# One step of a recurrent mixer in a further order of its instructions on four engines

## The edit

Instructions are moved; none is added, dropped or resized. On TensorE the centring product goes ahead of the first half of `value`; the gate and bonus products go ahead of P of level 1; the first half of `key` goes between the scores u0 and u1; `decay` goes ahead of P of level 3; `sums` goes ahead of z. VectorE picks y0 to y3 in one run after the decay's minimum, and takes the transposes of v, k and b and the tail products in a further order. ScalarE and GpSimd have their instructions in a further order too. The core of the diff:

```diff
             if Cs:
                 invert(3)
+            if A:
+                e.wait_ge(act.sem, act["A.exp_z"])
+                e.tensor_scalar(col(e1), col(e1), float(np.exp(-FLOOR)), None, ALU.min).then_inc(dve.sem, dve.step("A.min"))
             if Bs:
                 mask_scores("y", 0)
                 mask_scores("y", 1)
-            if A:
-                e.wait_ge(act.sem, act["A.exp_z"])
-                e.tensor_scalar(col(e1), col(e1), float(np.exp(-FLOOR)), None, ALU.min).then_inc(dve.sem, dve.step("A.min"))
-            if Bs:
                 mask_scores("y", 2)
+                mask_scores("y", 3)
+            if D:
+                e.wait_ge(base_sems[(turn - 1) % SETS], 16 * B)
+                e.wait_ge(pe.sem, pe["D.out"])
+                e.tensor_tensor(col(acc), col(BANK["out"]), col(base), ALU.add).then_inc(dve.sem, dve.step("D.acc"))
+            if Cs:
+                state_of(0)
...
                 e.transpose(chunks(out["kT"]), key_units(1, 3)).then_inc(dve.sem, dve.step("B.kT"))
                 e.transpose(chunks(out["bT"]), key_units(0, 3)).then_inc(dve.sem, dve.step("B.bT"))
-                mask_scores("y", 3)
-            if D:
-                e.wait_ge(base_sems[(turn - 1) % SETS], 16 * B)
-                e.wait_ge(pe.sem, pe["D.out"])
-                e.tensor_tensor(col(acc), col(BANK["out"]), col(base), ALU.add).then_inc(dve.sem, dve.step("D.acc"))
-            if Cs:
-                state_of(0)
-            if A:
+                mask_scores("y", 4)
...
                 e.wait_ge(act.sem, act["A.decayed"])
                 e.tensor_tensor(col(k2), col(k), col(tail), ALU.mult).then_inc(dve.sem, dve.step("A.k2"))
+            if Bs:
+                mask_scores("y", 5)
             if Cs:
                 state_of(1)
...
             if Cs:
                 part_of(1)
-            if A:
-                e.wait_ge(pe.sem, pe["A.gate1"])
-                e.activation(col(hid_gs[turn % SETS]), BANK["gate1"][:, 0:P], ACT.Tanh).then_inc(act.sem, act.step("A.hid_g"))
-                e.wait_ge(pe.sem, pe["A.low_wa"])
-                e.activation(hid_w[0:64, :], BANK["low_wa"][0:64, 0:P], ACT.Tanh).then_inc(act.sem, act.step("A.hid_w"))
-                e.activation(hid4[64:P, :], BANK["low_wa"][64:P, 0:P], ACT.Identity, bias=wt["cols"][64:P, TAIL:TAIL + 1]).then_inc(
-                    act.sem, act.step("A.hid_a"))
             if D:
                 e.wait_ge(dve.sem, dve["D.normed"])
                 for g in range(G):
                     e.activation(grp(mixed, g), grp(mixed, g), ACT.Identity, bias=wt["ln_b"][:, g:g + 1],
                                  scale=wt["ln_w"][:, g:g + 1]).then_inc(act.sem, act.step(f"D.affine{g}"))
             if A:
+                e.wait_ge(pe.sem, pe["A.low_wa"])
+                e.activation(hid_w[0:64, :], BANK["low_wa"][0:64, 0:P], ACT.Tanh).then_inc(act.sem, act.step("A.hid_w"))
+                e.activation(hid4[64:P, :], BANK["low_wa"][64:P, 0:P], ACT.Identity, bias=wt["cols"][64:P, TAIL:TAIL + 1]).then_inc(
+                    act.sem, act.step("A.hid_a"))
+                e.wait_ge(pe.sem, pe["A.gate1"])
+                e.activation(col(hid_gs[turn % SETS]), BANK["gate1"][:, 0:P], ACT.Tanh).then_inc(act.sem, act.step("A.hid_g"))
+            if Cs:
+                part_of(2)
+            if A:
                 e.wait_ge(pe.sem, pe["A.low_k"])
                 e.activation(hid4[0:32, :], BANK["low_k"][0:32, 0:P], ACT.Tanh).then_inc(act.sem, act.step("A.hid_kkk"))
                 e.activation(hid4[32:64, :], BANK["low_k"][32:64, 0:P], ACT.Identity, bias=wt["cols"][32:64, TAIL:TAIL + 1]).then_inc(
                     act.sem, act.step("A.hid_mk"))
-            if Cs:
-                part_of(2)
-            if A:
                 e.wait_ge(pe.sem, pe["A.decay"])
                 e.activation(col(e1), col(BANK["decay"]), ACT.Exp, scale=-1.0).then_inc(act.sem, act.step("A.exp_z"))
...
                 part_of(3)
             if A:
                 e.wait_ge(pe.sem, pe["A.low2"])
+                e.activation(col(sq), col(BANK["key"]), ACT.Square).then_inc(act.sem, act.step("A.sq"))
+                e.wait_ge(pe.sem, pe["A.low2"])
                 e.activation(col(tna), col(BANK["aaa"]), ACT.Tanh, scale=-0.5).then_inc(act.sem, act.step("A.tna"))
                 e.activation(col(tnma), col(BANK["ma"]), ACT.Tanh, scale=-0.5).then_inc(act.sem, act.step("A.tnma"))
                 e.activation(col(thmk), col(BANK["mk"]), ACT.Tanh, scale=0.5).then_inc(act.sem, act.step("A.thmk"))
-                e.wait_ge(pe.sem, pe["A.low2"])
-                e.activation(col(sq), col(BANK["key"]), ACT.Square).then_inc(act.sem, act.step("A.sq"))
...
                 for g in range(G):
                     mm = e.transpose(BANK["x"][:, g * P:(g + 1) * P], grp(xn_rows, g), wt["ident"][:, :])
                 mm.then_inc(pe.sem, pe.step("A.x"))
-            if Bs:
-                clear(e, "value")
-                e.wait_ge(dve.old, dve.ago("A.xf3"))
-                project(BANK["value"], wt["value"], C, lambda g: grp(xf[3], g), part_=(0, 2))
             if D:
                 clear(e, "centre")
                 e.wait_ge(act.old, act.ago("C.y1"))
                 e.matmul(BANK["centre"][:, :], wt["centre"][:, :], col(yTs[(turn - 1) % 2]), start=True, stop=True).then_inc(
                     pe.sem, pe.step("D.centre"))
+            if Bs:
+                clear(e, "value")
+                e.wait_ge(dve.old, dve.ago("A.xf3"))
+                project(BANK["value"], wt["value"], C, lambda g: grp(xf[3], g), part_=(0, 2))
             if Cs:
                 P_of(0)
             if A:
@@ -1191,8 +1187,6 @@
                         mm = e.matmul(BANK[f"delta{f}"][:, g * P:(g + 1) * P], wt["maa_w2"][head(f), g * P:(g + 1) * P],
                                       mix[head(f), :], start=True, stop=True)
                 mm.then_inc(pe.sem, pe.step("A.delta"))
-            if Cs:
-                P_of(1)
             if D:
                 clear(e, "gate")
                 project(BANK["gate"], wt["gate_w2"], 0, lambda g: col(hid_gs[(turn - 3) % SETS]), steps=1).then_inc(
@@ -1203,6 +1197,8 @@
                 for g in range(G):
                     mm = e.matmul(BANK["bonus"][:, g * P:(g + 1) * P], grp(bonus_ones, g), grp(rk, g), start=True, stop=True)
                 mm.then_inc(pe.sem, pe.step("B.bonus"))
+            if Cs:
+                P_of(1)
             if A:
                 low("gate1", 0)
                 low("low_wa", 1)
@@ -1210,14 +1206,17 @@
                 Q_of(1)
             if Bs:
                 score("u", 0)
+            if A:
+                clear(e, "key")
+                e.wait_ge(dve.sem, dve["A.xf2"])
+                project(BANK["key"], wt["key_w"], C, lambda g: grp(xf[2], g), again=True, part_=(0, 2))
+            if Bs:
                 score("u", 1)
                 score("u", 2)
             if Cs:
                 P_of(2)
             if A:
                 low("low_k", 2)
-                clear(e, "key")
-                project(BANK["key"], wt["key_w"], C, lambda g: grp(xf[2], g), again=True, part_=(0, 2))
             if Bs:
                 score("u", 3)
             if Cs:
@@ -1225,15 +1224,14 @@
             if A:
                 project(BANK["key"], wt["key_w"], C, lambda g: grp(xf[2], g), again=True, part_=(2, 4)).then_inc(
                     pe.sem, pe.step("A.key"))
-            if Cs:
-                P_of(3)
-            if A:
                 clear(e, "decay")
                 e.wait_ge(act.sem, act["A.hid_w"])
                 for g in range(G):
                     mm = e.matmul(BANK["decay"][:, g * P:(g + 1) * P], wt["decay_w2"][0:96, g * P:(g + 1) * P], hid_w[0:96, :],
                                   start=True, stop=True)
                 mm.then_inc(pe.sem, pe.step("A.decay"))
+            if Cs:
+                P_of(3)
             if Bs:
                 score("u", 4)
                 score("u", 5)
@@ -1251,13 +1249,13 @@
             if Bs:
                 score("y", 0)
                 score("y", 1)
-            if Cs:
-                z_of(0)
             if A:
                 clear(e, "sums")
                 e.wait_ge(act.sem, act["A.sq"])
                 e.matmul(BANK["sums"][:, :], wt["head_ones"][:, :], col(sq), start=True, stop=True).then_inc(
                     pe.sem, pe.step("A.sums"))
+            if Cs:
+                z_of(0)
             if Bs:
                 score("y", 2)
                 score("y", 3)
```

More of the change, by code:

```diff
@@ L545, in time_mix @@
             "A.lerp33 A.xf3 B.u2.0 B.u2.1 B.u2.2 B.u2.3 C.T2 C.I2 B.u3.0 B.u3.1 B.u3.2 B.u3.3 B.u4.0 B.u4.1 "
[3 rows of a table removed]
-            "B.y5.3 A.scan A.b A.k2 C.shrunk1 C.state1").split()
[3 rows of a table added]
+            "B.y5.0 B.y5.1 B.y5.2 B.y5.3 C.shrunk1 C.state1").split()
         ACT_STEPS = (
-            "A.carried A.x B.ek3 B.ek012 A.mix D.squares C.P0 B.v B.eq D.lnv D.rstd C.P1 A.hid_g A.hid_w A.hid_a "
```

(57 more changed lines are left out.)

## The program it belongs to

```python
xrg, xwa, xk, xv = x + (xprev - x) * (time_maa + deltas)      # four mixed inputs
r, k, v = xrg @ receptance.T, xk @ key_w.T, xv @ value.T
g  = tanh(xrg @ gate_w1.T) @ gate_w2.T
w  = -softplus(-(time_decay + tanh(xwa @ time_decay_w1.T) @ time_decay_w2.T)) - 0.5
kk = normalise_per_head(k + tanh(xk @ time_kkk_w1.T) @ time_kkk_w2.T)
a, ma, mk = sigmoid(low-rank products of xwa, xwa, xk)
k  = (k * ma + k * a * (1 - ma)) * exp(w * mk);  b = -kk * a
S  = S * exp(w) + (S @ kk) b^T + v k^T;  y = S @ r            # token after token, per head
out = (groupnorm(y) + bonus(r, k) * v) * g @ output.T
```

## The kernel as it stood

| what | value |
|---|---|
| median of 3 runs | 8180.78 us (8170.95 to 8197.32) |
| the profiled execution's own time, its span | 8203.1 us, 8201.3 us |
| TensorE products busy | 6520.2 us, 80% of the span |
| VectorE busy | 3749.2 us, 46% |
| ScalarE busy | 1930.0 us, 24% |
| GpSimd busy | 1517.6 us, 19% |
| mean granted TensorE clock | 0.863 of full speed |

### One profiled run, no edit

The page is one execution under the profiler, slowest core; times in us unless marked ns, Lnnn a source line. Parts: engine busy times, 40 slices in busy tenths (PEclk is TensorE's granted clock), DMA queues, the critical chain, the costliest instruction groups (busy, mean ns, idle before and its releaser), DMA issues. The chain is left out here.

```text
span 8201.3 us, 333398 instructions
## 1 busy us (share of the span) xinstructions
PE 6520.2 (80%) x155496; PEld 4946.8 (60%) x155496; DVE 3749.2 (46%) x8807; ACT 1930.0 (24%) x3488; POOL 1517.6 (19%) x1366
## 2 busy tenths in 40 slices
PE   5213888888888888888888888888876999999999
PEld 5212777777777777777777777777763444444444
DVE  3563656656566565655656666665651000000000
ACT  2001233323333322333233333333321111111110
POOL 0003212112121221212112121212212201221210
PEclk6555898888988888888888989888987999999999
DMA  4001000000000000000000000000002211112210
GB/s 146 23 0 39 11 14 13 11 16 12 14 13 13 14 12 15 11 14 13 12 15 12 14 13 14 13 12 15 12 11 82 73 63 46 59 56 68 73 63 11
DMA packets 130118, 233.33 MB, mean 28 GB/s; under 512 B 40065, under 2 KB 41345, under 8 KB 127745
## 3 DMA queue, kind: packets, MB, share of 16 engines
q1 hardware_dynamic: 111360, 161.73, 6.5%
q0 software_dynamic: 17408, 50.51, 1.9%
HBM read 161.44 MB, written 50.76 MB: 26 GB/s over the span
## 5 line engine op out<-in xcount | busy, mean ns | idle before, releaser
L658 DVE COPY_PREDICATED time_raw<-time_known,w_bank 128x96 f32<-128x96 int32 (+6 forms) x3072 | 829.5, 273 | 417.9 <-PE w_bank L1089 337.4
L1530 PE MATMUL moe_bank<-moe_hT,moe_w 128*128 128x512 f32 x2048 | 920.2, 592 | 6.3 <-DVE moe_hT L1457 6.3
L1542 PE MATMUL moe_bank<-moe_w,moe_hidden 128*128 128x512 f32 x2048 | 919.3, 592 | 0.0
L1465 DVE TENSOR_TENSOR moe_result<-moe_bank,moe_acc_rows 128x512 f32<-128x512 f32 x64 | 39.7, 682 | 1663.0 <-PE moe_bank L1542 1663.0
L1530 PEld LDWEIGHTS moe_bank<-moe_hT,moe_w 128*128 128x128 f32 x2048 | 388.5, 190 | 494.2 <-issue 486.0
L1542 PEld LDWEIGHTS moe_bank<-moe_w,moe_hidden 128*128 128x128 f32 x2048 | 389.1, 190 | 489.8 <-issue 488.1
L1146 PE MATMUL w_bank<-time_ys,time_state 32*32 32x32 f32 x8192 | 509.9, 213 | 92.9 <-issue 92.9
L1142 PE MATMUL w_bank<-time_turned_yb,time_corr 32*32 32x32 f32 x8192 | 503.9, 223 | 84.3 <-issue 84.3
L1142 PEld LDWEIGHTS w_bank<-time_turned_yb,time_corr 32*32 32x32 f32 x8192 | 466.1, 118 | 127.9 <-issue 127.9
L1482 ACT ACTIVATE moe_hidden<-moe_bank,moe_b 128x512 f32<-128x512 f32 x256 | 175.9, 687 | 1500.6 <-PE moe_bank L1530 1500.5
L1144 PE MATMUL w_bank<-time_turned_yk,time_vT 32*32 32x32 f32 x8192 | 501.4, 213 | 34.2 <-issue 33.5
(11 more groups left out here) (250 smaller groups left out, 12913.7 us busy)
## 6 DMA issues: line engine op xcount, KB each, us to landing
moe_w<-in_w SPq DMA_DIRECT2D x56, 1024.0 KB, 6.8
mid_xn<-a_xn SPq DMA_DIRECT2D x8, 2064.0 KB, 7.1
a_x<-in_x SPq DMA_DIRECT2D x8, 2048.0 KB, 9.7
time_xn_rows<-mid_xn SPq DMA_DIRECT2D x128, 128.0 KB, 2.7
time_base<-in_x SPq DMA_DIRECT2D x128, 128.0 KB, 3.0
mid_acc<-time_mixed SPq DMA_DIRECT2D x128, 128.0 KB, 2.3
moe_w<-in_w SPq DMA_DIRECT2D x2, 4096.0 KB, 24.7
moe_b<-in_b SPq DMA_DIRECT2D x8, 256.0 KB, 3.2
```

Source lines behind the costliest of these rows:

```text
L658: e.copy_predicated(by_raw[:, "uy".index(q), n0:n1, :, 0:8 * j + 8], known[:, "uy".index(q), :, :, mine].to_broadcast([P, n1 - n0, 2, 8 * ...
L1530: got = e.matmul(up[at % 4][:, :], w1[:, g * F + k * P:g * F + (k + 1) * P], hT[:, g * CAP + half * HALF:g * CAP + (half + 1) * HALF], sta ...
L1542: got = e.matmul(down[t][:, :], hidden[at % 4][:, t * P:(t + 1) * P], tile(w2, k), start=k == 0, stop=k == FC - 1)
```

## Timing with the edit

Run time went up by 2.2%.

| kernel | median | spread | runs |
|---|---|---|---|
| before | 8176.4 us | 8170.95 to 8197.32 | 4 |
| changed | 8359.1 us | 8355.28 to 8364.04 | 4 |

The ratio is 1.0219, with a 95% interval of 1.0200 to 1.0238: the changed kernel is slower by about 183 us. Its profiled execution took 8364.04 us and its span is 8362.3 us; TensorE's mean granted clock fell from 0.863 to 0.848.

What follows compares the result with a forecast made beforehand. TensorE was taken to bound the mixer's turn, VectorE only in one stretch up to `xf2`. The sum was 8180.78 + 221, about 8400 us, with lower clock and shorter issue stops as smaller opposing terms; range 8275 to 8500 us.

Steps and rivals of the forecast that it cites:

- TensorE cannot go on to u1 while `key` waits: TensorE after u0: it works in order, so with `key` ahead of u1 it can only wait for `xf2`.
- 3.45 us of hidden work a turn come after the wait, 221 us: TensorE's u1, u2 (2.16 us) and P of level 2 (1.29 us), formerly hidden, run after `xf2`: 64 x 3.45 = 221 us.
- About 1 us a turn of lower clock behind the wait, 64 us: TensorE after the idle stretch: it comes back slower, up to 1.5 us a turn, about 1 us on average.
- The two together, 285 us over the run: The `key` move's two costs: hidden work exposed, 3.45 us a turn, and lower clock, about 1 us a turn.
- 1 us a turn back from shorter issue stops, 64 us: Moved gate, bonus, `decay` and `sums` shorten TensorE's issue stops inside P and Q, 3.5 us a turn; 1 us back.
- the strongest way to a faster kernel: All 3.5 us of issue stops and 1.5 us of ScalarE waits and low clock go: about 8085 us; faster, chance 0.08.
- the bonus move gives little: Bonus ahead of P of level 1: its wait for the normalised output replaces the stop there, so little is gained.
- The run of y0 to y3, the late transposes, and the orders of ScalarE and GpSimd give almost nothing: These moves lie beside TensorE's chain and cost or give almost nothing.

## Review

### Why the prediction was right, and where its sizes were off

The main cause is the first half of `key` set ahead of u1. It reads `xf2`, which VectorE forms only after picking u0, taking level 1 of the inverse and mixing, 4.36 us in all. TensorE used to fill that time with u1, u2 and P of level 2; now it stands 290.2 us over the 64 turns, 4.5 us in each, and VectorE in turn stands waiting for u1, 5.54 us in the turn shown. With only `key` put back the kernel took 0.9919 of the time before; with only `key` moved it took 1.0295; and with `key` left in its new place but `xf2` formed earlier, so that the wait was 89.0 us, it took 0.9932. The whole change took 1.0219.

- *TensorE cannot go on to u1 while `key` waits.* This held: in a stretch of 4.50 us it ran no product and one weight load. The Trainium skill says, in TensorE: Matmul & The Clock Gate, Step-by-step: what each phase is for, that products stay in program order and that only weight loads are pulled ahead; the trace agrees on the products, with none in those 4.50 us. The one weight load is `key`'s own, begun 0.03 us before the stretch ends, so it shows no pulling ahead.
- *3.45 us of hidden work a turn come after the wait, 221 us.* The mechanism held. The idle time bears the size out: 290.2 us before `key`, less the 81.3 us before `low_k` that come back when `key` is put back, is 209 us, 3.3 us a turn.
- *About 1 us a turn of lower clock behind the wait, 64 us.* This held in kind, and for `key` about in size: `key` took 365.0 us in the changed kernel and 293.9 us with `key` put back, 1.1 us a turn. But `low_k`, the first product that needs `xf2` when `key` is put back, took 99.9 us there and 74.1 us in the changed kernel, so that the two together lost 45 us, 0.7 us a turn. In one turn the granted clock was 0.50 over the wait and over the 3.75 us of `key` behind it, where 16 products took 1.95 us in the kernel before. The Trainium skill, in TensorE: Matmul & The Clock Gate, What's actually happening, calls the half-rate state the default, which activity releases; the trace agrees, with 0.50 behind 4.50 us without a product and 1.00 again by the time P of level 2 runs, after `key`, u1 and u2.
- *The two together, 285 us over the run.* This term was too large: made alone, the move measured 2.95% (2.71 to 3.20%) against the kernel before in the same runs, and taken out of the whole change 3.0%, some 245 us. Part of the difference is the 26 us that `low_k` took less, and part was absorbed by stops that the wait replaces: the idle time before P and Q products is 107.7 us in the changed kernel and 142.7 us with `key` put back, 35 us less. That these are all of it was not tested.
- *1 us a turn back from shorter issue stops, 64 us.* The other moves together measured 0.8%, some 66 us (44 to 89 us by the interval). The size was right, but its parts were not, so there is luck in it: from the kernel before to the one with only `key` put back, the issue stops in P and Q fell from 239.1 to 110.3 us, 2.0 us a turn, and `low_wa` and the low-rank products wait 87 us less, while the bonus came to wait 115 us more. That all 3.5 us of stops a turn would go, the strongest way to a faster kernel, did not come about. That the bonus move gives little held: with gate and bonus put back alone the kernel took 1.0195, against 1.0219 with overlapping intervals.
- *The run of y0 to y3, the late transposes, and the orders of ScalarE and GpSimd give almost nothing.* Not tried one by one; only the 0.8% of all the other moves together is measured. Which of them gives it stays open.

The time of 8359 us lay 41 us under the forecast 8400 us, about as much as the cost of moving `key` had been put too high: 245 us where 285 us were counted.

### What to carry to other kernels

Before a product is moved forward on an engine that works in order, look at when the other engine finishes its operand, and at what work stood between: that work, not the product, is what the wait exposes. The exposed time, plus the lower clock behind the gap, can be read from the trace before anything is built; here that gave 285 us where the move cost some 245 us. Where the early place is wanted, move the producer too: forming `xf2` ahead of the pick of u0 and level 1 of the inverse took 201 us of waiting away. The kernel then took 0.9932 of the time before, no less than with `key` left in its old place (0.9919).

### What the runs showed of the hardware

I had not expected that a wait and the issue stops of the small 32x32 products would trade so closely. Moving the gate and bonus products ahead of a block of small products made a wait of 120.8 us, and putting them back made it 3.7 us, but the idle time of that wait, the two kinds of small products and the product behind them was 246.9 us in the one and 258.9 us in the other. A move can also shift the time at the lower clock from one product to another. The centring product took 665 ns on average where it ran behind the first half of `value`, and 1053 ns where it came ahead of it, near the start of the turn; in one turn of each kernel the granted clock over it was 1.00 in the first place (3027.80 to 3028.75 us) and 0.50 in the second (3017.10 to 3018.80 us). A `value` product fell from 332 to 301 ns in exchange, and the two groups together were busy 407.0 us before and 409.6 us in the changed kernel, so over these two the move won nothing.
